# A graph network's four layers on one core: diagonal weights built first in a group, and destination rows by a reversed running copy and a direct load

## The chip, the core and the metric

The kernel runs on one core of a Trainium2 chip. The core has a matmul engine (TensorE, PE), VectorE (DVE), ScalarE (ACT), GpSimd (POOL) and SyncE (SP); here SP and GpSimd only issue DMAs. The time is the device time of one execution in microseconds (us).

## What is computed

A graph of N = 100000 nodes with 96 features and E = 25000 edges, sorted by destination, goes through four layers, each with a residual and a layer norm: three graph convolutions (`conv1` to `conv3`), a graph attention layer (`gat`), a message layer with batch norms over all nodes and all edges, and two hops of neighbour means. Cut to what matters here:

```
x = layernorm(x + gcn3(relu(gcn2(relu(gcn1(x))))))
x = layernorm(x + tanh(segment_softmax_sum(h[src], alpha) + bias))       # h = x @ W
# message layer, row = src, col = dst
node = batchnorm(relu(x @ W_node + b))                                   # all nodes
edge = batchnorm(relu(edge_attr @ W_edge + b))
msg  = batchnorm(relu(concat(x[row], x[col], edge) @ W_msg + b))
x = layernorm(x + node + segment_sum(msg, col))
x = layernorm(x + 0.5 * hop1 + 0.5 * hop2)
```

## The kernel before

**Slots and representatives.** The edges fill 25088 slots, 196 tiles of 128. Sorted by destination, the edges of one node stand side by side. A node with edges has one slot, its last, as representative (`isrep` is 1 there), and its features live in that slot's row of the tables `T[1]` to `T[5]`. The other slots of a node hold rows that nobody reads. Nodes without edges go through a dense chain of their own (`dense1`, `dense2`, `source3`, `final`), which runs beside some of the passes. `keepT` (8 bits) tells for each slot whether it has the destination of the slot before it. A sum over a node's edges is a running sum along the slots on VectorE, `tensor_tensor_scan(keep, data)`, state = keep x state + data (L369).

**Groups and turns.** A pass goes over the slots in groups of `TG` = 4 tiles, 512 slots (`GW`). `NJ` = 7 groups make a turn (i), `NI` = 7 turns make a pass: 49 groups. Each of the seven groups has its own ring slot (`ringG[:, j]`, `ringS[:, j]`, `ringO[:, j]`); the loop over j is written out and the loop over i is a hardware loop.

**A convolution pass** (`conv_dve`, `conv_pe`, `conv_act`, `conv_sp`; `first_*` for conv1). For a group j:

- SP loads `ringS` (and `ringG`, where the pass has `m`); GpSimd gathers `ringG` by four indirect DMAs in the others.
- VectorE builds four diagonal tiles `Wd` for group j+2 (`build_W`, L358) and ScalarE four `Dg` (`diag`, L498; L655 in conv1). Both have two buffers, so both wait for the segment products of group j.
- TensorE transposes and weights the rows by a product with the diagonal tiles (`seg`, L466 and L468), one group ahead; VectorE scans (`scan_group`, L369); TensorE multiplies by the weight matrix (`rows_`, L479).
- In the group j, ScalarE does the tail of j (relu, or tanh for gat), then the root for the layer norm of j-1 (`root`, L515), then `diag` of j+2. VectorE does the scan of j, the residual and statistics of j-1 (`ln_sum`, L387 to L405), the scaling of j-2 (`ln_scale`, L412 and L416), then `build_W` of j+2. With a relu tail there is no norm.

An engine runs its list in order, so what stands first in the list and waits holds all behind it. `spread` puts the groups of conv2, conv3 and hop1 between the steps of the dense chain. conv1, gat and hop2 have none beside them.

**mlp** takes each slot's row of `T[4]` (`ringS`), transposes it on TensorE (L916), VectorE copies it out of PSUM to `ndt(j % 4)[:, 0]` (L944), TensorE multiplies it with the node weights (L923), ScalarE takes relu and the sums (L954, L957) to `ndt[:, 1]`, and SP stores both halves to `NDT` (L889). Four buffers go round.

**msg** works out the messages. GpSimd gathers the source rows to `ringG` and, by a second list `gr_i` (the representative of each slot), the destination rows to `ringS`, both from `T[4]`: eight indirect DMAs for a group (`gather_pool`, L330). TensorE transposes both (`turned`, L1039, L1041) and multiplies the edge attributes (L1042). VectorE takes the sources out (L1110, signal `y`), ScalarE the destinations (L1080, `xdT`) and the edge features (L1081, `heT`, signal `th`). TensorE forms the message with three products for each tile (`message`, L1052 to L1054, signal `cv`). ScalarE takes relu and square (L1090, L1092), VectorE adds both up (L1118, L1120) and later scans. TensorE does `turned` of the next group and the transpose of the message (`seg`, L1062) behind `message`. The four steps of one group have single buffers.

After msg come `join`, `source3`, `hop1` and `hop2`; hop2 gathers four tiles and scatters four for each group on GpSimd. The passes are split by barriers over all engines.

Of the kernel before, what the change touches and what calls it, by code (L numbers as in the profile page):

```python
# [46 lines left out]
def build(nc, a):  # L47
# [5 lines left out]
    with ExitStack() as ctx:  # L53
# [68 lines left out]
        gr_i = sb("gr_i", [P, ET + TI], I32)  # L122
# [21 lines left out]
        keepT = sb("keepT", [P, EP], U8)  # L144
# [263 lines left out]
        def ln_scale(p, i, j):  # L408
            dve = nc.vector
            b, g = j % 2, i * NJ + j  # L410
            dve.wait_ge(S("sq"), at(p, "sq", g + 1))
            dve.reciprocal(sdv[:, b], sdv[:, b]).then_inc(S("rc"), 1)  # L412
            dve.wait_ge(S("rc"), at(p, "rc", g + 1))
            dve.wait_ge(S(f"o{j}"), at(p, f"o{j}", i * 16))
            for t in range(TG):
                ins = dve.tensor_scalar(ringO[:, j, t], yb[:, b, t], mv[:, b, t, 0:1], sdv[:, b, t:t + 1],  # L416
                                        ALU.subtract, ALU.mult)
            ins.then_inc(S("out"), 1)

# [71 lines left out]
        def conv_act(p):  # L491
# [26 lines left out]
            with act.Fori(0, NI) as i:  # L518
                def group(j):
                    tail(i, j)  # L520
                    if ln and j:
                        root(i, j - 1)
                    if p["own"] and j + 2 < NJ:
                        diag(i, j + 2)
                if p["own"]:
                    diag(i, 0)
                    diag(i, 1)
                spread(p["beside"], i, p["dense_act"], group)
                if ln:
                    root(i, NJ - 1)  # L530
# [117 lines left out]
        def first_act(p):  # L648
# [9 lines left out]
            with act.Fori(0, NI) as i:  # L658
                diag(i, 0)
                diag(i, 1)  # L660
                for j in range(NJ):
                    g = i * NJ + j
# [9 lines left out]
                    if j + 2 < NJ:  # L672
                        diag(i, j + 2)

        def first_dve(p):
# [26 lines left out]
            with dve.Fori(0, NI) as i:  # L702
                build_W(p, i, 0, p["w"])
                build_W(p, i, 1, p["w"])
                for j in range(NJ):
                    scan_group(p, i, j)
                    if j:
                        side2(i, j - 1)
                    if j + 2 < NJ:
                        build_W(p, i, j + 2, p["w"])  # L710
# [157 lines left out]

        def mlp_sp(p):
            sp = nc.sync  # L870

            def load_mask_row(i, j):
# [4 lines left out]
                             LINE[2:3].rearrange("r (g e) -> g r e", e=GW)[i * NJ + j]).then_inc(S(f"m{j}"), 16)  # L877
            for j in range(NJ):
                load_group(dict(p, m=None), sp, 0, j)

            def turn(i, last):
                load_mask_row(i, 0)
                load_mask_row(i, 1)
                for j in range(NJ):
# [4 lines left out]
                    sp.dma_start(NDT[i * NJ + j], ndt(j % NB)).then_inc(S(f"o{j}"), 16)  # L889
                    if not last:  # L890
                        load_group(dict(p, m=None), sp, i + 1, j)
            with sp.Fori(0, NI - 1) as i:
                turn(i, False)
            turn(NI - 1, True)
# [38 lines left out]
        def mlp_dve(p):  # L933
            dve = nc.vector
            with dve.Fori(0, NI) as i:
                for j in range(NJ):
# [7 lines left out]
                    dve.tensor_copy(ndt(j % NB)[:, 0], ps[0:D, DB + j % 2, 0:GW]).then_inc(S("y"), 1)  # L944
# [51 lines left out]
        xdT, heT = wc[0:D, GW:2 * GW], wc[0:D + 2, 2 * GW:3 * GW]  # L996
# [31 lines left out]
        def msg_pe(p):  # L1028
# [3 lines left out]
            def turned(i, j):  # L1032
                g = i * NJ + j
                pe.wait_ge(S(f"g{j}"), at(p, f"g{j}", (i + 1) * (16 * TG * 2)))
# [5 lines left out]
                for t in range(TG):  # L1040
                    pe.transpose(ps[0:D, DB + 1, t * P:(t + 1) * P], ringS[:, j, t], ident[:])  # L1041
                pe.matmul(ps[0:D + 2, DB + 2, 0:GW], WE[:], aux[:, j], start=True, stop=True).then_inc(S("D"), 1)  # L1042

            def message(i, j):
# [3 lines left out]
                pe.wait_ge(S("u"), at(p, "u", before(i, j)))  # L1048
                for t in range(TG):
# [3 lines left out]
                    pe.matmul(o, xdT[:, e], WM[:, 1], start=False, stop=False)  # L1053
# [19 lines left out]
        def msg_act(p):  # L1073
            act = nc.scalar

            def evict(i, j):
# [3 lines left out]
                act.activation(xdT, ps[0:D, DB + 1, 0:GW], ACT.Copy)  # L1080
# [665 lines left out]
        def beside(name, first, m):  # L1746
# [15 lines left out]
        add_pass("gat", ln_sig + "D th", NJ, slots=(0, 1, 1, 0, 1), kind="conv", m=GX, s=T[3], own=True,  # L1762
                 w=wE, W=W["G"], tail="tanh", out=T[4])
        add_pass("mlp", "seg y cv th out", slots=(0, 1, 1, 0, 1), kind="mlp", s=T[4])
        add_pass("msg", "D seg z cv y th u sq out", NJ, GS, slots=(2 * TG, 1, 0, 1, 1), kind="msg",
                 gather=(gx_i, gr_i), ngather=2)
# [9 lines left out]
        def prepare_sp():  # L1776
# [54 lines left out]
            sp.dma_start(keepT[:], KEEP.rearrange("(o e) -> o e", o=1).to_broadcast([P, EP])).then_inc(sem("lined"), 16)  # L1831
            sp.wait_ge(sem("lined"), m + 16)

        def prepare_dve():
            dve = nc.vector
            for t, v in ((ones, 1.0), (onesr, 1.0), (one, 1.0), (zero, 0.0), (WE, 0.0), (mb2, 0.0),
                         (zT, 1.0), (gs_i, 0), (gd_i, 0), (gi_i, 0), (gx_i, 0), (gr_i, 0), (gn_i, 0), (go_i, N), (tabs, 0.0)):
# [5 lines left out]
            link(dve, "dve", dve.memset(wh[D:D + 1], 1.0))  # L1843
            link(dve, "dve", dve.memset(w1[D:D + 1], 1.0))
# [48 lines left out]
            L(dve.tensor_copy(gr_i[:, 0:ET], repf[:]))  # L1893
# [237 lines left out]
        def _(pool):  # L2131
# [18 lines left out]
            gather_pool(PQ["msg"], (ringG, ringS), (T[4], T[4]))  # L2150
# [176 lines left out]
```

## Time and profile before

| | us |
|---|---|
| median of 3 runs | 6216.61 (6210.91 to 6233.72) |
| the profiled execution | 6220.6 |
| its span | 6218.8 |

| engine | busy us | share of the span |
|---|---|---|
| PE | 4080.5 | 66% |
| DVE | 2954.3 | 48% |
| POOL | 2267.7 | 36% |
| ACT | 2219.7 | 36% |

A stage is a stretch between barriers, and none of them has the limit of the whole. So the profile is read by stretch: who is busy in it, at what granted TensorE clock (1.00 is 2.4 GHz, 0.50 is 1.2 GHz), and what the engines wait for. A row of the timeline gives start, duration, engine and line, and in brackets how long the engine was idle before and who ended that.

### The profile page before, as it was taken

Reading aid. Unit: us, or ns where it says so; the run is one execution under the profiler, and the core shown is the slowest. Engines: PE = TensorE matmul, PEld = TensorE weight load, DVE = VectorE, ACT = ScalarE, POOL = GpSimd, SP = SyncE. Lnnn points to the kernel's source line nnn. Section 1 sums busy time; section 2 is a strip of 40 time slices with the busy share of each in tenths; the row PEclk is TensorE's granted clock in tenths of the full one; section 3 lists DMA queues with packets and bytes.
Section 4 is the critical chain, followed back from the end, with each engine's and each line's share of the span. In section 5 each row is a group of like instructions: output and inputs, shape, how many; then the busy total and the mean of one; then the engine's idle time right before and its main releaser. Section 6 shows DMA issues by size and latency. Waiting matters only on the chain. (4 is left out here: it accounts for less than half of the span.)

```text
span 6218.8 us, 90693 instructions
## 1 busy us (share of the span) xinstructions
PE 4080.5 (66%) x22724; PEld 3107.2 (50%) x22724; DVE 2954.3 (48%) x9962; ACT 2219.7 (36%) x4947; POOL 2267.7 (36%) x2356
## 2 busy tenths in 40 slices
PE   4158778788777777786015555878568888896332
PEld 1035455566666555554015542656556666675332
DVE  1035555554555676765555542322343444445554
ACT  3135565543455555554004443222002333342000
POOL 3757677200443322301730001777000333202777
PEclk9999899999899888898556666676667888897555
DMA  1023566554444444433422235222344433345442
GB/s 43 2 68 90 138 164 166 150 134 122 110 119 106 118 121 113 122 88 94 114 68 62 67 85 145 78 80 77 101 116 118 123 114 113 109 140 115 69 72 55
DMA packets 1007874, 635.89 MB, mean 102 GB/s; under 512 B 861796, under 2 KB 947091, under 8 KB 1007625
## 3 DMA queue, kind: packets, MB, share of 16 engines
q1 hardware_dynamic: 932488, 539.64, 31.6%
q0 software_dynamic: 75264, 95.01, 7.5%
q14 instruction: 92, 0.75, 0.0%
q8 instruction: 30, 0.49, 0.0%
HBM read 315.91 MB, written 320.33 MB: 102 GB/s over the span
## 5 line engine op out<-in xcount | busy, mean ns | idle before, releaser
L330 POOL DMA_INDIRECT ringG<-T,stg x980 | 944.4, 964 | 3046.4 <-DVE stg L339 2753.0
L466 PE MATMUL ps<-Wd,ringG 128*96 128x128 f32 x1960 | 438.1, 343 | 688.8 <-issue 248.6
L466 PEld LDWEIGHTS ps<-Wd,ringG 128*96 128x96 f32 x1960 | 337.8, 213 | 757.9 <-issue 748.7
L369 DVE TENSOR_TENSOR_SCAN zT<-keepT,zT,ps 96x512 f32<-96x512 f32 x343 | 436.1, 1271 | 432.2 <-PE ps L466 216.1
L515 ACT ACTIVATE sdv<-mv,epsc 128x4 f32<-128x4 f32 x196 | 58.3, 297 | 939.3 <-DVE mv L405 938.6
L1658 PE MATMUL ps<-AN,wh 97*125 97x128 f32 (+1 forms) x2016 | 386.1, 272 | 0.0
L1657 PE MATMUL ps<-cent,w 96*125 96x128 f32 (+1 forms) x2016 | 386.0, 272 | 0.0
L1695 DVE TENSOR_REDUCE dss<-wq 125x4 f32<-125x384 f32 (+1 forms) x252 | 139.3, 553 | 517.1 <-ACT wq L1678 517.1
L1436 PE MATMUL ps<-cent,wx 96*125 96x128 f32 x1600 | 338.7, 295 | 37.7 <-DVE wh L1506 37.1
L1515 DVE TENSOR_TENSOR wq<-wq,wc 125x384 f32<-125x384 f32 x200 | 104.0, 557 | 487.2 <-ACT wq L1481 486.8
L1201 POOL DMA_INDIRECT ringG<-TN,stg x196 | 191.5, 977 | 387.8 <-DVE stg L339 311.7
L1437 PE MATMUL ps<-W3C,wh 97*125 97x128 f32 x1600 | 329.1, 289 | 0.0
L1428 PE MATMUL ps<-wx,W 96*96 96x500 f32 x400 | 194.7, 610 | 181.5 <-DMA wx<-in_xT 181.5
L1436 PEld LDWEIGHTS ps<-cent,wx 96*125 96x125 f32 x1600 | 263.7, 206 | 100.0 <-DVE wh L1506 98.7
L1657 PEld LDWEIGHTS ps<-cent,w 96*125 96x125 f32 (+1 forms) x2016 | 302.7, 187 | 17.3 <-issue 17.3
L1651 PE MATMUL ps<-w,WN 96*96 96x500 f32 (+1 forms) x504 | 290.8, 721 | 16.9 <-DMA w<-X2L 9.4
L1658 PEld LDWEIGHTS ps<-AN,wh 97*125 97x125 f32 (+1 forms) x2016 | 299.9, 187 | 0.0
L468 PE MATMUL ps<-Dg,ringS 128*96 128x128 f32 x1176 | 281.6, 330 | 0.0
L1458 PE MATMUL ps<-w,WN 97*96 97x500 f32 x400 | 211.1, 654 | 98.8 <-DVE w L1522 98.6
L358 DVE TENSOR_SCALAR Wd<-ident,wE 128x128 f32<-128x128 f32 x1176 | 253.2, 285 | 20.5 <-issue 18.4
L1437 PEld LDWEIGHTS ps<-W3C,wh 97*125 97x125 f32 x1600 | 261.7, 205 | 0.0
L1432 PE MATMUL ps<-wh,W 96*96 96x500 f32 x400 | 202.8, 631 | 85.2 <-ACT wh L1467 85.2
(347 smaller groups left out, 10035.4 us busy)
## 6 DMA issues: line engine op xcount, KB each, us to landing
ringS<-T SPq DMA_DIRECT2D x294, 192.0 KB
T<-ringO SPq DMA_DIRECT2D x245, 192.0 KB, 2.2
wx<-in_xT SPq DMA_DIRECT2D x200, 187.5 KB, 5.5
T<-wc SPq DMA_DIRECT2D x200, 187.5 KB
T<-wq SPq DMA_DIRECT2D x200, 187.5 KB
X2T<-w SPq DMA_DIRECT2D x200, 187.5 KB
w<-X2T SPq DMA_DIRECT2D x200, 187.5 KB, 2.4
out_x<-wc SPq DMA_DIRECT2D x200, 187.5 KB
```

The lines of the kernel that those rows point to most:

```text
L330: pool.indirect_dma_start(ring[:, j, t, :], None, table, bass.IndirectOffsetOnAxis(ap=stg[:, k, TG * j + t:TG * j + t + 1], axis=0)).then_ ...
L358: ins = dve.tensor_scalar(Wd[:, j % 2, t], ident[:], w[:, ds(tile, 1)], None, ALU.mult)
L369: dve.tensor_tensor_scan(zT[0:D, b], keepT[0:D, ds(g * GW, GW)], ps[0:D, ZB + b], last, ALU.mult, ALU.add).then_inc(S("z"), 1)
L466: ins = pe.matmul(o, ringG[:, j, t], Wd[:, b, t], start=True, stop=not p["own"])
L468: ins = pe.matmul(o, ringS[:, j, t], Dg[:, b, t], start=False, stop=True)
L1432: pe.matmul(bank(p, c), W["2"][0:D, 0:D], cols(wh, p, c), start=True, stop=True).then_inc(R("p2"), 1)
L1436: pe.matmul(o, part(wx, p, c, q), cent[:], start=True, stop=False)
L1437: ins = pe.matmul(o, part(wh, p, c, q, D + 1), W3C[:], start=False, stop=True)
L1458: pe.matmul(bank(p, c), WN[:], cols(w2, p, c, D + 1), start=True, stop=True).then_inc(R("pn"), 1)
L1651: pe.matmul(bank(p, c), WN[0:D], cols(w2, p, c), start=True, stop=True).then_inc(R("pn"), 1)
L1657: pe.matmul(o, part(w2, p, c, q), cent[:], start=True, stop=False)
L1658: ins = pe.matmul(o, part(wh, p, c, q, D + 1), AN[:], start=False, stop=True)
```

## The change

1. In all convolution passes `build_W` of j+2 comes straight after the scan in VectorE's group, and `diag` of j+2 first in ScalarE's group.
2. gat multiplies the norm's factor by `isrep`, so that all rows of `T[4]` but the representatives' are zero.
3. mlp goes over the groups from the last to the first. In place of the copy out of PSUM VectorE runs a reversed scan with the keep mask of the next slot, which carries the representative's row down to all slots of its node. SP's and VectorE's loops over i are written out.
4. msg no longer gathers destination rows; SP loads `NDT[g][:, 0]`, already transposed, straight to one of four buffers `xdT_of(j)`, three groups ahead. The list `gr_i`, four transposes and an eviction go.

```diff
@@ ln_scale
+            if p["tail"] == "tanh":
+                dve.tensor_tensor(sdv[:, b], sdv[:, b], isrep[:, ds(g * TG, TG)], ALU.mult).then_inc(S("u"), 1)
+                dve.wait_ge(S("u"), at(p, "u", g + 1))
@@ conv_dve
                 def group(j):
                     scan_group(p, i, j)
+                    if j + 2 < NJ:
+                        build_W(p, i, j + 2, p["w"])
...
-                    if j + 2 < NJ:
-                        build_W(p, i, j + 2, p["w"])
@@ conv_act
                 def group(j):
+                    if p["own"] and j + 2 < NJ:
+                        diag(i, j + 2)
                     tail(i, j)
                     if ln and j:
                         root(i, j - 1)
-                    if p["own"] and j + 2 < NJ:
-                        diag(i, j + 2)
@@ first_act, first_dve: the same two moves
...
+        def down(i, j):
+            return (NI - 1 - i) * NJ + NJ - 1 - j
@@ mlp_sp
+            def load_rows(i, j):
+                sp.dma_start(ringS[:, j], table_rows(T[4], down(i, j))).then_inc(S(f"s{j}"), 16)
...
-                    sp.dma_start(NDT[i * NJ + j], ndt(j % NB)).then_inc(S(f"o{j}"), 16)
+                    sp.dma_start(NDT[down(i, j)], ndt(j % NB)).then_inc(S(f"o{j}"), 16)
...
-            with sp.Fori(0, NI - 1) as i:
-                turn(i, False)
-            turn(NI - 1, True)
+            for i in range(NI):
+                turn(i, i == NI - 1)
@@ mlp_dve
-            with dve.Fori(0, NI) as i:
+            link(dve, "dve", dve.memset(ndt((NJ - 1) % NB)[:, 0], 0.0))
+            for i in range(NI):
...
-                    dve.tensor_copy(ndt(j % NB)[:, 0], ps[0:D, DB + j % 2, 0:GW]).then_inc(S("y"), 1)
+                    dve.wait_ge(S("y"), at(p, "y", g))
+                    after = ndt((j - 1) % NB if j else (NJ - 1) % NB)[:, 0, 0:1]
+                    dve.tensor_tensor_scan(ndt(j % NB)[:, 0, ::-1], keepT[0:D, ds(down(i, j) * GW + 1, GW)][:, ::-1],
+                                           ps[0:D, DB + j % 2, 0:GW][:, ::-1], after,
+                                           ALU.mult, ALU.add).then_inc(S("y"), 1)
@@ msg
+        def xdT_of(j):
+            return w1[0:D, j % 4 * GW:(j % 4 + 1) * GW]
...
+            def load_ends(i, j):
+                sp.dma_start(xdT_of(j), NDT[i * NJ + j][:, 0]).then_inc(S(f"s{j}"), 16)
             for j in range(NJ):
                 load(0, j)
+                if j < 3:
+                    load_ends(0, j)
...
                     if not last:
                         load(i + 1, j)
+                    sp.wait_ge(S("cv"), at(p, "cv", g + 1))
+                    sp.nop(nofuse=True)
+                    if j + 3 < NJ:
+                        load_ends(i, j + 3)
+                    elif not last:
+                        load_ends(i + 1, j + 3 - NJ)
@@ msg_pe
-                pe.wait_ge(S(f"g{j}"), at(p, f"g{j}", (i + 1) * (16 * TG * 2)))
+                pe.wait_ge(S(f"g{j}"), at(p, f"g{j}", (i + 1) * (16 * TG)))
...
-                for t in range(TG):
-                    pe.transpose(ps[0:D, DB + 1, t * P:(t + 1) * P], ringS[:, j, t], ident[:])
...
+                pe.wait_ge(S(f"s{j}"), at(p, f"s{j}", (i + 1) * 16))
...
-                    pe.matmul(o, xdT[:, e], WM[:, 1], start=False, stop=False)
+                    pe.matmul(o, xdT_of(j)[:, e], WM[:, 1], start=False, stop=False)
@@ msg_act
-                act.activation(xdT, ps[0:D, DB + 1, 0:GW], ACT.Copy)
@@ gathers
-            gather_pool(PQ["msg"], (ringG, ringS), (T[4], T[4]))
+            gather_pool(PQ["msg"], (ringG,), (T[4],))
```

`keepT` gets eight more columns of zeros, and the preparation no longer builds `gr_i`.

## Rows read from the trace of the kernel before

**Rows 1.** Busy us of PE, PEld, DVE, ACT, POOL; clock, DMA share, GB/s.

```profile
1575.00:1990.00 415.00, 311.04 (x2095) 254.54 (x2096) 225.04 (x747) 206.91 (x519) 185.61 (x196) 0.95 0.44 116
1990.00:2920.00 930.00, 712.41 (x4223) 533.45 (x4222) 623.43 (x2469) 506.96 (x1143) 186.57 (x196) 0.89 0.40 108
3240.00:3686.00 446.00, 237.24 (x1176) 226.43 (x1176) 235.58 (x923) 200.67 (x370) 0.00 (x0) 0.66 0.25 63
3686.00:3850.00 164.00, 101.05 (x294) 47.63 (x294) 33.65 (x49) 73.41 (x196) 0.00 (x0) 0.74 0.66 179
3862.00:4376.00 514.00, 407.69 (x1862) 309.36 (x1862) 146.97 (x224) 102.51 (x196) 377.29 (x392) 0.69 0.27 76
5686.00:6218.00 532.00, 177.95 (x784) 163.75 (x784) 269.17 (x1011) 14.57 (x49) 385.24 (x392) 0.54 0.42 69
```

**Rows 2.** Timeline in msg: start, us, engine, line, operation, idle before.

```profile
3884.73 0.49 ACT L1090 ACTIVATE ringO<-ps 128x384 f32<-128x384 f32 x1 [5.61 <-PE ps L1054]
...
4007.41 0.69 DVE L1110 COPY wq<-ps 96x512 f32<-96x512 f32 x1 [1.10 <-PE ps L1042]
...
4008.39 0.49 PE L1052 MATMUL ps<-WM,wq 96*128 96x128 f32 x2 [0.59 <-ACT wc L1081]
...
4008.72 0.94 POOL L330 DMA_INDIRECT ringS<-T,stg  x1 [0.30 <-issue]
...
4011.52 0.49 ACT L1090 ACTIVATE ringO<-ps 128x384 f32<-128x384 f32 x1 [3.19 <-PE ps L1054]
...
4012.61 0.55 DVE L1120 TENSOR_TENSOR acc<-acc,yb 128x384 f32<-128x384 f32 x1
```

**Rows 3.** Waits in gat: total us, times, longest us.

```profile
PE ps L466 <- ACT Dg L498: 152.0, 36, 9.7
```

**Rows 4.** Timeline in gat, one group in the middle of a turn.

```profile
3407.66 0.86 DVE L358 TENSOR_SCALAR Wd<-ident,wE 128x128 f32<-128x128 f32 x4
...
3411.79 1.28 DVE L369 TENSOR_TENSOR_SCAN zT<-keepT,zT,ps 96x512 f32<-96x512 f32 x1 [3.27 <-PE ps L468]
3413.28 1.28 ACT L511 ACT_TABLE_LOAD   x1 [5.76 <-PE ps L479]
...
3415.10 0.56 DVE L387 TENSOR_TENSOR yb<-yb,ringS 128x384 f32<-128x384 f32 x1 [2.03 <-ACT yb L511]
...
3416.59 1.26 ACT L498 ACTIVATE Dg<-ident,wS 128x128 f32<-128x128 f32 x4
3416.83 0.14 DVE L412 RECIPROCAL sdv<-sdv 128x4 f32<-128x4 f32 x1
3417.01 1.05 DVE L416 TENSOR_SCALAR ringO<-yb,mv,sdv 128x96 f32<-128x96 f32 x4
...
3418.10 0.71 PE L466 MATMUL ps<-Wd,ringG 128*96 128x128 f32 x2 [4.91 <-ACT Dg L498]
```

**Rows 5.** Timeline of DVE in gat: the scans that bound one turn and its end.

```profile
3437.93 1.27 DVE L369 TENSOR_TENSOR_SCAN zT<-keepT,zT,ps 96x512 f32<-96x512 f32 x1 [3.30 <-PE ps L468]
...
3483.91 1.28 DVE L369 TENSOR_TENSOR_SCAN zT<-keepT,zT,ps 96x512 f32<-96x512 f32 x1 [4.05 <-PE ps L468]
...
3499.97 1.28 DVE L369 TENSOR_TENSOR_SCAN zT<-keepT,zT,ps 96x512 f32<-96x512 f32 x1 [3.69 <-PE ps L468]
```

**Rows 6.** Timeline in conv2: three waits behind ScalarE.

```profile
1663.18 0.37 DVE L1518 RECIPROCAL drs<-dsd 125x4 f32<-125x4 f32 x2 [0.96 <-ACT dsd L1484]
...
1679.75 0.43 PE L466 MATMUL ps<-Wd,ringG 128*96 128x128 f32 x2 [1.08 <-ACT Dg L498]
...
1687.09 1.92 PE L1432 MATMUL ps<-wh,W 96*96 96x500 f32 x4 [1.06 <-ACT wh L1467]
```

**Rows 7.** Timeline in mlp: VectorE's copy.

```profile
3773.61 0.69 DVE L944 COPY wq<-ps 96x512 f32<-96x512 f32 x1 [1.81 <-DMA NDT<-wq]
```

**Rows 8.** Line 727, other scans: ns shortest, median, longest; first, last start.

```profile
L727 DVE TENSOR_TENSOR_SCAN rv<-keepB,rv x6: 395/410/426, 3193.2 to 3223.6; 128x128 f32<-128x128 f32 x3, 68x128 f32<-68x128 f32 x3
...
L727 DVE TENSOR_TENSOR_SCAN rv<-keepF,rv x2: 395/410/425, 3218.7 to 3219.1; 128x128 f32<-128x128 f32 x1, 68x128 f32<-68x128 f32 x1
```

More of the change, by code:

```diff
@@ L121, in build @@
         gx_i = sb("gx_i", [P, ET + TI], I32)
-        gr_i = sb("gr_i", [P, ET + TI], I32)
         gn_i = sb("gn_i", [P, ET + TI], I32)
@@ L143, in build @@
         keep_b = sb("keep_b", [P, 2, P], U8)
-        keepT = sb("keepT", [P, EP], U8)
+        keepT = sb("keepT", [P, EP + 8], U8)
         ringG = sb("ringG", [P, NJ, TG, D])
@@ L661, in first_act @@
                 for j in range(NJ):
+                    if j + 2 < NJ:
+                        diag(i, j + 2)
                     g = i * NJ + j
@@ L671, in first_act @@
                     act.activation(ringO[:, j], rows_bank(j), ACT.Relu).then_inc(S("out"), 1)
-                    if j + 2 < NJ:
-                        diag(i, j + 2)
         def first_dve(p):
@@ L706, in first_dve @@
                     scan_group(p, i, j)
+                    if j + 2 < NJ:
+                        build_W(p, i, j + 2, p["w"])
                     if j:
                         side2(i, j - 1)
-                    if j + 2 < NJ:
-                        build_W(p, i, j + 2, p["w"])
                     side1(i, j)
@@ L876, in load_mask_row @@
                 sp.dma_start(x2_rows(j, slice(D, D + 1)),
-                             LINE[2:3].rearrange("r (g e) -> g r e", e=GW)[i * NJ + j]).then_inc(S(f"m{j}"), 16)
+                             LINE[2:3].rearrange("r (g e) -> g r e", e=GW)[down(i, j)]).then_inc(S(f"m{j}"), 16)
             for j in range(NJ):
-                load_group(dict(p, m=None), sp, 0, j)
+                load_rows(0, j)
             def turn(i, last):
@@ L888, in turn @@
                     sp.nop(nofuse=True)
-                    sp.dma_start(NDT[i * NJ + j], ndt(j % NB)).then_inc(S(f"o{j}"), 16)
+                    sp.dma_start(NDT[down(i, j)], ndt(j % NB)).then_inc(S(f"o{j}"), 16)
                     if not last:
-                        load_group(dict(p, m=None), sp, i + 1, j)
-            with sp.Fori(0, NI - 1) as i:
-                turn(i, False)
-            turn(NI - 1, True)
+                        load_rows(i + 1, j)
+            for i in range(NI):
+                turn(i, i == NI - 1)
             for j in range(NJ):
@@ L993, in emlp_act @@
                                           accum_out=stE[:, 1, ds(g, 1)]).then_inc(S("out"), 1)
-        xdT, heT = wc[0:D, GW:2 * GW], wc[0:D + 2, 2 * GW:3 * GW]
+        heT = wc[0:D + 2, 2 * GW:3 * GW]
+        def xdT_of(j):
+            return w1[0:D, j % 4 * GW:(j % 4 + 1) * GW]
         def xsT_of(j):
@@ L1761, in build @@
         add_pass("att", "y out", 0, GS, slots=(TG, 0, 1, 0, 1), kind="att", gather=(gx_i,), s=T[3])
-        add_pass("gat", ln_sig + "D th", NJ, slots=(0, 1, 1, 0, 1), kind="conv", m=GX, s=T[3], own=True,
+        add_pass("gat", ln_sig + "D th u", NJ, slots=(0, 1, 1, 0, 1), kind="conv", m=GX, s=T[3], own=True,
                  w=wE, W=W["G"], tail="tanh", out=T[4])
         add_pass("mlp", "seg y cv th out", slots=(0, 1, 1, 0, 1), kind="mlp", s=T[4])
-        add_pass("msg", "D seg z cv y th u sq out", NJ, GS, slots=(2 * TG, 1, 0, 1, 1), kind="msg",
-                 gather=(gx_i, gr_i), ngather=2)
+        add_pass("msg", "D seg z cv y th u sq out", NJ, GS, slots=(TG, 1, 1, 1, 1), kind="msg",
+                 gather=(gx_i,))
         add_pass("join", "cv y st mv sq rc out", slots=(0, 1, 1, 1, 1), kind="join", tail="copy")
@@ L1830, in prepare_sp @@
             sp.wait_ge(sem("lined"), m)
-            sp.dma_start(keepT[:], KEEP.rearrange("(o e) -> o e", o=1).to_broadcast([P, EP])).then_inc(sem("lined"), 16)
+            sp.dma_start(keepT[:, 0:EP], KEEP.rearrange("(o e) -> o e", o=1).to_broadcast([P, EP])).then_inc(sem("lined"), 16)
             sp.wait_ge(sem("lined"), m + 16)
@@ L1836, in prepare_dve @@
             for t, v in ((ones, 1.0), (onesr, 1.0), (one, 1.0), (zero, 0.0), (WE, 0.0), (mb2, 0.0),
-                         (zT, 1.0), (gs_i, 0), (gd_i, 0), (gi_i, 0), (gx_i, 0), (gr_i, 0), (gn_i, 0), (go_i, N), (tabs, 0.0)):
+                         (zT, 1.0), (gs_i, 0), (gd_i, 0), (gi_i, 0), (gx_i, 0), (gn_i, 0), (go_i, N), (tabs, 0.0)):
                 link(dve, "dve", dve.memset(t[:], v))
@@ L1843, in prepare_dve @@
             link(dve, "dve", dve.memset(wh[D:D + 1], 1.0))
+            link(dve, "dve", dve.memset(keepT[:, EP:EP + 8], 0))
             link(dve, "dve", dve.memset(w1[D:D + 1], 1.0))
@@ L1892, in prepare_dve @@
             to_cols_dve(isrep)
-            L(dve.tensor_copy(gr_i[:, 0:ET], repf[:]))
             L(dve.tensor_scalar(tmp[1][:], tmp[1][:], float(N), None, ALU.subtract))
```

## The prediction

> **What bounds the kernel now.** I first read the busy times by stage. No engine fills the whole span, and the stages stand one behind the other between barriers, so each has its own limit. The stages that the change touches are in [rows 1]: conv2 (with the dense chain beside it), conv3 (the same), gat, mlp, msg and, at the end, hop2.
>
> In msg GpSimd is the limit. It issues 392 gathers, eight for a group of 512 slots. One takes 0.94 us and the next starts 0.30 us later with nothing to wait for [rows 2]: 8 x 1.25 = 10.0 us for a group, and 514 us / 49 groups = 10.5 us is what the stage takes. TensorE, VectorE and ScalarE wait for the landings.
>
> In gat no engine is the limit (VectorE is busy for 236 of 446 us, TensorE for 237): it is a chain of waits. TensorE waited 152.0 us in 36 places for the diagonal tiles Dg of ScalarE [rows 3]. The timeline shows why [rows 4]: ScalarE starts its tanh table load when the rows of group j are there (3413.28), then comes tanh, a second table load, the root of group j-1, and only then the four Dg of group j+2 (3416.59, 1.26 us). TensorE starts the segment products of j+2 at 3418.10, after 4.91 us of idling. A turn of seven groups lasts from 3437.93 to 3499.97, 62.0 us, and of those the turn's end takes 3483.91 to 3499.97, 16.1 us [rows 5].
>
> conv2 holds TensorE at 311 of 415 us. In each turn TensorE waits about 1 us at three places where ScalarE's Dg work lies ahead of what is waited for: at 1663.18 VectorE waits 0.96 us for a root that is behind Dg, at 1679.75 TensorE waits 1.08 us for Dg itself, and at 1687.09 it waits 1.06 us for an eviction behind Dg and a table load [rows 6]. hop2 is GpSimd again: 392 indirect DMAs in 532 us [rows 1].
>
> **The change part by part.**
>
> *Dg first in ScalarE's group (conv1, conv2, conv3, gat).* Nothing is added or removed; four instructions of 0.31 us each move ahead of the group's tail and root. Their only wait is for the segment products of group j, which TensorE issued one group before. So the move adds no wait that could hold what is queued behind (tail, root, the dense chain's steps). In conv1 Dg already follows the last eviction of the group before, with the same neighbours on both sides; only the turn's start differs. I take 0.
>
> *Wd first in VectorE's group (all convs).* The scan ahead of it waits for the same segment products, so this adds no wait either. It pushes the layer norm of the group back by 0.86 us [rows 4] and brings Wd forward by the same or more. VectorE's sum is unchanged.
>
> *gat.* With Dg and Wd ready early, the segment products of j+2 need only the scan of group j, and the next to come late is VectorE's own queue. Its sum for a group from [rows 4]: scan 1.28, Wd 0.86, from the residual sum to the reciprocal 1.73 (3415.10 to 3416.83), reciprocal to scaling 0.18, scaling 1.05: 5.10 us. The new product of sdv with isrep (128x4) and its wait are like the reciprocal with its wait, 0.18 more (bounds 0.1 and 0.3): 5.28 us. ScalarE needs 3413.28 to 3417.85, 4.57 us, and then the wait for `out`; TensorE's mean is 237/49 = 4.8 us at the present mixed clock. Both are under 5.28, so I take VectorE as the bound. A turn is then: first step scan and Wd 2.1, second step without scaling 2.1 + 1.73 = 3.9, four steps of 5.28 = 21.1, and the turn's end, whose chain (two tanh, two roots, first weights, first products) keeps its form, 16.1 less about 1 for Wd and Dg out of the way: 15.0. Sum 42.1 us against 62.0: 19.9 x 7 = 139 us less. Bounds: 100 (steps of 6.7) and 150.
>
> *conv2.* The three waits of [rows 6] go: 0.96 + 1.08 + 1.06 = 3.1 us x 7 turns = 22 us less (bounds 0, if TensorE's next wait takes them back, and 35). *conv3.* There is no tail on ScalarE, only the root, which waits for VectorE; Dg moves into that wait, but the statistics come 0.86 us later because of Wd. The difference, 1.26 - 0.86 = 0.4 us, for 49 groups is 20 us at most and 0 at least; I take 5, as most groups there hide it under TensorE (712 of 930 us busy [rows 1]). hop1 has no Dg and no norm; hop2 stays with GpSimd: 0.
>
> *msg.* Four of eight gathers go: GpSimd needs 5.0 us for a group. Gone as well are four transposes on TensorE and one eviction on ScalarE. Added is one load of 192 KB on SP's queue, issued three groups ahead, behind the stores and behind a wait for `cv` of the same group that the scan before it has implied. Behind it are only the next group's stores. So it is hidden: three groups are over 15 us. If that cover were gone, the issue and landing of a load would stand in each group, at most the 3 to 5 us that the gathers give back. Next to come late is the chain of one group. From [rows 2], at 2.4 GHz: first message product 4008.39 to ScalarE's relu at 4011.52, 3.13 us; relu start to the second sum of VectorE 1.09, the sum 0.55, the eviction 0.69 and its signal about 0.15: 2.5 us. Together 5.6 us, over the 5.0 of GpSimd. ScalarE's part of it (102.5/49 = 2.1 us for four instructions, of which one goes) is shorter. At 1.2 GHz the product phase is 5.61 - 3.19 = 2.4 us longer [rows 2], and the products between (one transposed group, the edge product) up to twice the 2.5 us: 8.1 to 10.5, middle 9.3 us. The granted clock was 0.69 here, a mix of the two levels of 1.2 and 2.4 GHz, with TensorE waiting for a landing in nearly each group, and 0.95 in conv2, where its gaps are about 1 us [rows 1, 6]; the new chain leaves it gaps of some tenths, so I take nine groups in ten at the high level: 0.9 x 5.6 + 0.1 x 9.3 = 6.0 us. 49 x 6.0 = 294, with 12 us for the first landing and 5 for the end 311 us, against 514: 203 us less. Bounds 120 and 235 (GpSimd's 5.0 with the ends).
>
> The Trainium skill (TensorE: Matmul & The Clock Gate, A second HAM failure mode) says that short idles of TensorE between groups can make its clock swing between the two levels although it is mostly at work. In this trace msg swings (0.69) with long waits and conv2 with short ones does not (0.95). By that page the message stage would stay mixed, which is the first rival below.
>
> *mlp.* VectorE's copy of 0.69 us becomes a reversed scan over 512 columns, which I price by the forward one, 1.28 us: 0.6 us more. VectorE is busy for 34 of 164 us there, and waits for the landing of stores [rows 7]; four buffers go round. Lower bound 0.6/4 = 0.15 us for each of 49 groups (only the ring's round trip grows), upper 0.6: 7 to 28 us; I take 14. Each scan waits for the one before it, but 1.3 us is far from the 3.35 us of a group. That direction costs nothing I take from [rows 8]: scans with keepB run backwards, those with keepF forwards, and both take 395 to 426 ns. Writing out the seven turns in the SP and VectorE programs I take at 0, no row shows otherwise (bounds -5 and +10).
>
> [...]
>
> Preparation loses one small copy and one memset and gains one: 0. **Sum:** -139 - 22 - 5 - 203 + 14 = -355 us. The profiled execution took 6220.6 us, 4 above the median of 6216.6 and inside its spread; 6220.6 - 355 = 5866, rounded to 5865.
>
> **The rivals.**
>
> 1. *The low clock holds in msg.* For it: 0.69 now, and the chain alternates between products and evictions. Against: the gaps left are some tenths of a us. Price: groups of 9.3 us, 49 x 9.3 + 17 = 473, only 41 less: 5866 + 162 = 6028. Chance 0.12.
>
> 2. *gat is held by ScalarE's two table loads* [rows 4]: if tanh, loads, root and Dg don't overlap with the wait for `out`, a step is about 4.57 + 2.9 (the statistics and scaling in line) = 7.5 instead of 5.28. Four long steps x 2.2 x 7 = 62: 5928. For it: ScalarE is in line with VectorE twice in each group. Against: root and tanh belong to different groups. Chance 0.10.
>
> [...] Chance 0.05.
>
> 4. *Slower than before:* in mlp the scans are one chain on VectorE, so with a reversed 8-bit keep operand on a slow path the chain becomes the stage's bound. It decides from 3.35 us for a scan, and eats the whole gain of 369 us from 3.35 + 369/49 = 10.9 us; at 12 us the kernel takes 6270. [rows 8] speak against a factor of eight. Chance 0.02.
>
> 5. *The order is changed but not the time in conv2, and gat gains by Wd alone*: if ScalarE reaches Dg late in any case, 22 and some 60 us go: 5948. Against: its wait is over one group earlier. Chance 0.03.
>
> **How the numbers follow.** The forecast as worked out, with its own bounds (5790 to 5960), has 0.68. With rivals 2, 3 and 5, which all end under 5960, 0.86 is held by 5790 to 5960; reaching to 5990 takes in msg at its lower bound in part and leaves out rival 1 and rival 4. The range is 5790 to 5990. A measurement of this kernel can tell about 0.5%, 31 us, from no change. All cases but rival 4 end more than that below 6217: faster 0.96, same 0.02 (several steps at their worst bounds at once), slower 0.02.
>
> **What would show it.** After: msg some 310 us long with GpSimd idle for a part of each turn and a granted clock over 0.85; no TensorE wait for Dg in gat, scans there 5.3 us apart, the stage about 307 us; conv2 near 393; in mlp scans of 1.3 us and a stage near 178 us. The prediction is wrong if msg's clock stays at 0.7, if scans in mlp take over 2 us, or if in gat a new wait on ScalarE's tanh takes the place of Dg.

## The result and the profile after

The changed kernel takes 5866.62 us (median of 4 runs, 5859.98 to 5875.39), the kernel before, run beside it, 6220.89 us. The ratio is 0.943, with a 95% interval of 0.9407 to 0.9454. The profiled execution has a span of 5873.6 us, against 6218.8 before. I cut both spans at the first or last instructions of the same kind and compared the stretches:

| stretch | before | after | change | forecast |
|---|---|---|---|---|
| start to conv1 | 1187.3 | 1193.1 | +6 | 0 |
| conv1 and conv2 | 800 | 783 | -17 | -22 |
| conv3 | 944 | 933 | -10 | -5 |
| attention weights | 316.8 | 316.2 | 0 | 0 |
| gat, first tanh to mlp's first transpose | 443.6 | 283.2 | -160 | -139 |
| mlp and what follows to the barrier | 159.7 | 158.0 | -2 | +14 |
| msg | 518.5 | 364.0 | -154 | -203 |
| msg's end to the last instruction | 1839.7 | 1832.8 | -7 | 0 |

The changes are taken before rounding. The dense chain runs across the end of conv2, so the split between the second and the third row is good to about 1 us; their sum, 1743.5 us before and 1716.6 after, has sharp ends. The rest of the span's -345 us is rounding and the short stretches between. The windows by stage, with the columns of [rows 1], for conv2, conv3, gat, mlp, msg and hop2 after:

```profile
1580.00:1978.00 398.00, 320.30 (x2089) 266.78 (x2090) 223.94 (x747) 207.89 (x519) 185.91 (x196) 0.90 0.45 120
1978.00:2899.00 921.00, 710.69 (x4230) 531.42 (x4228) 622.60 (x2469) 505.88 (x1142) 186.69 (x196) 0.89 0.41 109
3219.00:3504.00 285.00, 172.43 (x1176) 161.25 (x1176) 236.51 (x972) 201.66 (x370) 0.00 (x0) 0.78 0.38 98
3509.00:3667.00 158.00, 96.91 (x294) 45.95 (x294) 62.51 (x49) 73.34 (x196) 0.00 (x0) 0.76 0.67 182
3677.00:4041.00 364.00, 310.82 (x1682) 245.59 (x1682) 141.29 (x214) 78.92 (x147) 188.41 (x196) 0.79 0.37 108
5338.00:5873.00 535.00, 178.45 (x784) 165.02 (x784) 265.00 (x1011) 14.57 (x49) 389.45 (x392) 0.56 0.42 69
```

In gat VectorE now works 237 of 285 us, so it is close to being the limit. The wait of [rows 3] has fallen from 152.0 us to 16.8. TensorE's other wait for weights, for Wd at the turns' ends, is as it was (47.9 us in 5 places before). The second line is new: before, no wait of TensorE for ScalarE's tanh stood in the list. Waits in gat after (total us, times, longest us):

```profile
PE ps L468 <- DVE Wd L357: 47.7, 6, 8.1
PEld ps L481 <- ACT yb L513: 44.4, 21, 3.4
...
PE ps L468 <- ACT Dg L500: 16.8, 21, 1.1
```

VectorE's scans of one turn answer to [rows 5], and two steps between them show what the queue holds:

```profile
3304.98 1.28 DVE L368 TENSOR_TENSOR_SCAN zT<-keepT,zT,ps 96x512 f32<-96x512 f32 x1 [3.70 <-PE ps L470]
3307.15 1.28 DVE L368 TENSOR_TENSOR_SCAN zT<-keepT,zT,ps 96x512 f32<-96x512 f32 x1
3311.00 1.28 DVE L368 TENSOR_TENSOR_SCAN zT<-keepT,zT,ps 96x512 f32<-96x512 f32 x1
3316.23 1.27 DVE L368 TENSOR_TENSOR_SCAN zT<-keepT,zT,ps 96x512 f32<-96x512 f32 x1
3321.33 1.27 DVE L368 TENSOR_TENSOR_SCAN zT<-keepT,zT,ps 96x512 f32<-96x512 f32 x1
3322.52 0.84 DVE L357 TENSOR_SCALAR Wd<-ident,wE 128x128 f32<-128x128 f32 x4
...
3325.27 0.16 DVE L414 TENSOR_TENSOR sdv<-sdv,isrep 128x4 f32<-128x4 f32 x1
3325.47 1.05 DVE L418 TENSOR_SCALAR ringO<-yb,mv,sdv 128x96 f32<-128x96 f32 x4
3326.44 1.27 DVE L368 TENSOR_TENSOR_SCAN zT<-keepT,zT,ps 96x512 f32<-96x512 f32 x1
3330.76 1.27 DVE L368 TENSOR_TENSOR_SCAN zT<-keepT,zT,ps 96x512 f32<-96x512 f32 x1
3345.68 1.28 DVE L368 TENSOR_TENSOR_SCAN zT<-keepT,zT,ps 96x512 f32<-96x512 f32 x1 [3.70 <-PE ps L470]
```

The turn is 40.7 us: steps of 2.17, 3.85, 5.23, 5.10, 5.11 and 4.32, and an end of 14.92. No idle time stands before the scans inside it, so VectorE's queue sets the steps, and the new wait for the tanh lies beside the path.

In msg the groups are not 6.0 us but mostly 7.2. ScalarE's relu marks them (timeline, one relu for each group; the last step goes over the end of a turn):

```profile
3759.99 0.49 ACT L1116 ACTIVATE ringO<-ps 128x384 f32<-128x384 f32 x1 [5.22 <-PE ps L1081]
3767.20 0.49 ACT L1116 ACTIVATE ringO<-ps 128x384 f32<-128x384 f32 x1 [5.30 <-PE ps L1081]
3774.41 0.49 ACT L1116 ACTIVATE ringO<-ps 128x384 f32<-128x384 f32 x1 [5.30 <-PE ps L1081]
3780.03 0.49 ACT L1116 ACTIVATE ringO<-ps 128x384 f32<-128x384 f32 x1 [3.71 <-PE ps L1081]
3787.24 0.49 ACT L1116 ACTIVATE ringO<-ps 128x384 f32<-128x384 f32 x1 [5.30 <-PE ps L1081]
3797.16 0.49 ACT L1116 ACTIVATE ringO<-ps 128x384 f32<-128x384 f32 x1 [6.24 <-PE ps L1081]
```

Of the 42 steps between relus inside the turns, 15 took 5.6 us, one 6.0 and 26 about 7.2 or more (279.6 us together). The six steps over a turn's end took 8.4 to 11.7 us, 58.0 together: there the transposes of the next turn's first group are queued behind the last message, and TensorE waits for their copy out of PSUM (1.28 us at 3791.49).

TensorE's timeline in the same stretch shows both clocks. The first product phase below starts at 0.46 us a pair and goes on at 0.64, the low level. The transposes and the edge product behind it (L1067, L1068) have the same times as in groups whose product phase is fast. The second product phase runs at 0.39 throughout:

```profile
3762.47 0.46 PE L1079 MATMUL ps<-WM,wq 96*128 96x128 f32 x2 [0.62 <-DVE wq L1136]
3763.43 0.64 PE L1079 MATMUL ps<-WM,wq 96*128 96x128 f32 x2
3764.71 0.64 PE L1079 MATMUL ps<-WM,wq 96*128 96x128 f32 x2
...
3766.85 0.60 PE L1067 MATMUL ps<-ident,ringG 128*96 128x128 f32 x4
3767.38 1.09 PE L1068 MATMUL ps<-aux,WE 6*98 6x512 f32 x2
...
3776.93 0.46 PE L1079 MATMUL ps<-WM,wq 96*128 96x128 f32 x2 [0.67 <-DVE wq L1136]
3777.67 0.39 PE L1079 MATMUL ps<-WM,wq 96*128 96x128 f32 x2
3778.34 0.39 PE L1079 MATMUL ps<-WM,wq 96*128 96x128 f32 x2
```

The step at the high level, 3774.41 to 3780.03, is 5.62 us, as forecast (5.6). In mlp the reversed scan takes the time of a forward one (groups of lines, mean ns behind the comma):

```profile
L955 DVE TENSOR_TENSOR_SCAN wq<-keepT,wc,ps 96x512 f32<-96x512 uint8 x21 | 26.8, 1276 | 21.0 <-DMA NDT<-wq 14.1 <-PE ps L924 6.6
```

### The profile page after: what moved, and what is told of

Read it like the earlier page. It is cut to its first block and busy times, and to the rows that moved or that the text cites. A ratio compares the mean times of both kernels' runs of the same rounds, so it can differ in the third digit from the quotient of the medians.

```text
span 5873.6 us, 89940 instructions
## 1 busy us (share of the span) xinstructions
PE 3921.1 (67%) x22528; PEld 2988.2 (51%) x22528; DVE 2972.0 (51%) x9995; ACT 2196.1 (37%) x4898; POOL 2082.3 (35%) x2160
## 5 line engine op out<-in xcount | busy, mean ns | idle before, releaser
L468 PE MATMUL ps<-Wd,ringG 128*96 128x128 f32 x1960 | 409.9, 326 | 542.9 <-issue 250.6
L468 PEld LDWEIGHTS ps<-Wd,ringG 128*96 128x96 f32 x1960 | 318.5, 202 | 604.1 <-issue 604.1
L1462 PE MATMUL ps<-cent,wx 96*125 96x128 f32 x1600 | 351.4, 305 | 39.2 <-DVE wh L1532 38.4
L1463 PE MATMUL ps<-W3C,wh 97*125 97x128 f32 x1600 | 341.8, 298 | 0.0
L1462 PEld LDWEIGHTS ps<-cent,wx 96*125 96x125 f32 x1600 | 276.2, 215 | 103.2 <-DVE wh L1532 101.5
L1463 PEld LDWEIGHTS ps<-W3C,wh 97*125 97x125 f32 x1600 | 273.8, 214 | 0.0
L470 PE MATMUL ps<-Dg,ringS 128*96 128x128 f32 x1176 | 252.5, 301 | 0.0
```

What stands on the lines that cost most here:

```text
L468: ins = pe.matmul(o, ringG[:, j, t], Wd[:, b, t], start=True, stop=not p["own"])
L470: ins = pe.matmul(o, ringS[:, j, t], Dg[:, b, t], start=False, stop=True)
L1462: pe.matmul(o, part(wx, p, c, q), cent[:], start=True, stop=False)
L1463: ins = pe.matmul(o, part(wh, p, c, q, D + 1), W3C[:], start=False, stop=True)
```

## The experiments

### The two halves of the change

**Only the two moves**, in the kernel before:

```diff
                     scan_group(p, i, j)
+                    build_W(p, i, j + 2, p["w"])
...
-                    build_W(p, i, j + 2, p["w"])
@@ conv_act
+                        diag(i, j + 2)
                     tail(i, j)
```

> Only the two moves (Wd and Dg first in their groups) in the kernel before. Theory (the parts are independent): conv1 to conv3 and gat give what they gave in the whole change, 27 us in the three convolutions and about 160 us in gat, and a few us more in gat since the product with isrep (0.16 us for each of 49 groups, 8 us) is not there; msg stays at 518. 6219 - 27 - 160 - 8 = 6024, ratio 0.969. Rival (gat owed part of its gain to something else in the change, such as the written-out loops or the table's other layout): gat loses clearly less than 160 and the time is over 6060.

Measured: 6016.27 us, ratio 0.9682 (0.9659 to 0.9704). gat lasts 271.7 us, 172 less than before and 11.5 less than in the whole change. The three convolutions to the attention weights lose 33 us, msg is 514. The moves alone carry all of gat's gain, and the product with `isrep` costs 11.5 / 49 = 0.23 us a group (in all eight kernels with both moves and the product gat lasts 283.1 to 284.2 us).

**Only the destination rows**, the whole change with both moves undone:

> The whole change with both moves undone: only isrep, the reversed scan and the direct load. Theory: msg 364 us as in the whole change, mlp 158, gat and the convolutions as before; the isrep product stands in gat's chain of waits at 0.16 to 0.2 us a group, 8 to 10 us. 6219 - 154 - 2 + 9 - 7 (the stages behind msg ran 7 us less) = 6065, ratio 0.975. Rival (msg's clock was lifted or lowered by how hot or busy the stages before it ran): msg differs from 364 by over 15 us.

Measured: 6037.1 us, ratio 0.9706 (0.969 to 0.9722). msg is 378.0 us at a clock of 0.75 in the profiled execution (the longest of the four, 6059.11), mlp 158.3. gat was expected 9 us longer and is 15 us shorter, 428.6, with 142.2 us of waiting for Dg and a clock of 0.69 against 0.66. The halves save 201 and 180 us, together 31 more than the whole change (351 by this kernel before). Of that 26.5 us stand in gat: the product costs 11.5 with the moves and went with a gain of 15 without them. Why the product helps there wasn't tried. The stage of msg is 14 us longer than in the whole change, just inside the 15 us beyond which the rival was to hold; a kernel below with the same instructions in msg has the same length (375.9).

**Only Dg first**, and **only Wd first**:

```diff
@@ conv_act, first_act: the first kernel
+                        diag(i, j + 2)
                     tail(i, j)
@@ conv_dve, first_dve: the second kernel
                     scan_group(p, i, j)
+                        build_W(p, i, j + 2, p["w"])
```

> Only Dg first in ScalarE's group, in the kernel before; Wd stays last in VectorE's. Theory A (Dg was the late one, since it stood behind the table loads and the root; the wait for Dg was 152 us in gat): gat gives most of it, 110 to 130 of 160 us, as the segment products then wait for Wd behind the scaling of VectorE, whose queue is 5.1 us a group in any order; conv2 and conv3 give 20 to 30. About 6219 - 120 - 25 = 6074. Theory B (both stood in each other's way, so that either alone leaves the other as the next wait at nearly the same place): under 60 us in gat, total over 6140.

> Only Wd first in VectorE's group, in the kernel before; Dg stays behind tail and root. Theory A (Dg was the late one): almost nothing in gat (under 30 us; the wait for Dg stays near 150 us) and nothing in conv2, about 6200, ratio 0.995 to 1.0; the layer norm's statistics come 0.86 us later and its root with them, so Dg may even come later and gat be longer by up to 0.86 x 49 = 42 us. Theory of the prediction's last rival (gat gains by Wd alone): gat gives over 60 us, total under 6160.

Measured: Dg alone 6027.16 us, ratio 0.9692 (0.9676 to 0.9708); Wd alone 6235.89 us, 1.0035 (1.0019 to 1.0051), 18 us slower than before by the medians; its profiled execution, 6226.77, is the fastest of five. gat: 281.9 us with Dg, 443.2 with Wd, 271.7 with both. The convolutions to the attention weights: 32 us less with Dg, 8 more with Wd, 33 less with both. So Dg was the late one everywhere. The nine kernels that have both moves differ by 11 us in these stages, so neither the 8 us nor where the 18 us of Wd alone arise is shown. With Dg alone the next wait in gat is Wd behind the scaling; over the 47.9 us that stand at the turns' ends it is 35 us in 28 places (waits in gat):

```profile
PE ps L466 <- DVE Wd L358: 83.0, 33, 8.8
PEld ps L466 <- issue: 57.0, 7, 9.0
PEld ps L466 <- DVE Wd L358: 44.7, 28, 2.7
```

With Wd alone the wait for Dg is what it was in [rows 3]:

```profile
PE ps L466 <- ACT Dg L498: 151.9, 36, 9.7
```

My expectation had 110 to 130 us for Dg in gat; it is 162. Moving Wd as well gives 10 us more in gat: the order of VectorE's queue matters little where the queue itself is the limit.

### What bounded msg, before and after

**Eight gathers again**:

```diff
-            gather_pool(PQ["msg"], (ringG,), (T[4],))
+            gather_pool(PQ["msg"], (ringG, ringS), (T[4], T[4]))
```

> The whole change, but msg issues eight gathers a group again: the second four fetch the source rows once more into ringS, which nobody reads, and TensorE waits for all eight. Transposes and eviction stay away. Theory A (GpSimd's 8 x 1.25 us a group were msg's limit before, and their removal is the whole gain): msg goes from 364 back to 500 to 518, the kernel to 5867 + 145 = 6010. Rival (the transposes and the eviction that went were part of the path too): groups clearly under the old 10.5 us, msg under 470, kernel under 5975.

Measured: 6018.81 us, ratio 0.9678 (0.9661 to 0.9695); msg 514.7 us. Without a transpose or an eviction put back, the stage is within 4 us of before. GpSimd runs through, one gather every 1.25 us:

```profile
3861.35 0.94 POOL L329 DMA_INDIRECT ringS<-T,stg  x1 [0.30 <-issue]
3862.60 0.94 POOL L329 DMA_INDIRECT ringS<-T,stg  x1 [0.30 <-issue]
```

The granted clock was even lower than before, 0.59 in place of 0.69, and the stage did not get longer by it: TensorE waits for rows in any case.

**Fillers in TensorE's gap**, four transposes of the identity, then, in the second kernel, one (`range(1)`):

```diff
@@ msg_pe, behind seg(i, j)
+                for t in range(TG):
+                    pe.transpose(ps[:, DB + 1, t * P:(t + 1) * P], ident[:], ident[:])
```

> The whole change, and behind the transposes of the message in msg four more transposes of the identity into a bank that nobody reads, in the gap where TensorE waits for the copies out of PSUM. Theory A (that gap, 0.6 us or more in each group, is what lets the granted clock fall to 0.79): clock over 0.9, groups of 6.0 to 6.3 us in place of 7.2, msg about 315, kernel about 5820. Theory B (the clock does not hang on this gap): clock stays near 0.79, and the four transposes, 0.5 to 1 us a group, cost what of them is longer than the wait that they stand in: msg 364 to 400, kernel 5867 to 5900.

> As the run with four filler transposes, with one in place of four: it takes some 0.15 us of the 0.6 us gap. Theory A1 (any shortening of the gap helps in proportion): clock 0.81 to 0.86, msg 345 to 360, kernel 5850 to 5865. Theory A2 (a gap that stays near half a us lets the clock fall as before): clock 0.79, msg 360 to 370, kernel within 10 us of 5867. Theory A3 (what counts is that more is done in each group, little is enough): clock over 0.9, msg 305 to 320, kernel about 5817.

Measured: with four 5817.33 us, ratio 0.9351 (0.9334 to 0.9367), msg 306.9 us; with one 5830.53 us, 0.9373 (0.9345 to 0.9401), msg 328.1 us. Windows of msg, four fillers and then one:

```profile
3671.00:3977.00 306.00, 271.64 (x1878) 212.34 (x1878) 140.34 (x213) 79.00 (x147) 187.07 (x196) 0.96 0.44 128
```

```profile
3675.00:4003.00 328.00, 279.93 (x1731) 216.90 (x1731) 141.08 (x213) 78.99 (x147) 189.10 (x196) 0.89 0.44 120
```

Work that nobody needs makes the kernel 49 us faster (5866.62 - 5817.33), and TensorE is busy for 272 us in place of 311. The gap ahead of the product phase is shorter, with four fillers and then with one:

```profile
3856.07 0.46 PE L1079 MATMUL ps<-WM,wq 96*128 96x128 f32 x2 [0.19 <-DVE wq L1138]
```

```profile
3857.89 0.46 PE L1079 MATMUL ps<-WM,wq 96*128 96x128 f32 x2 [0.52 <-DVE wq L1138]
```

Inside the turns looked at it is 0.19 to 0.26 us with four fillers at 0.96, 0.43 to 0.56 with one at 0.89, and 0.55 to 0.67 without at 0.79. A single one, 0.27 us long, brings back 36 of the 57 us that msg has to give here (364.0 - 328.1 of 364.0 - 306.9), though it moves the gap by only a tenth of a us. None of the three ranges set ahead for it was met: 0.89 and 328.1 us lie between A1 and A3.

That the clock, and not the chain, was what msg lost time by is shown by the steps between ScalarE's relus. The fast step is 5.58 us with and without fillers; what grows is the number of groups that have it. Of the 42 steps inside turns 15 are fast without fillers, 37 with one, all 42 with four. The six steps over a turn's end take 58.0, 60.2 and 45.4 us, so one filler is nearly enough inside a turn, and four are better at its end. The fillers shorten the gap and add work to each group at once; which of the two the clock answers to isn't separated here. The four executions with one filler lie 33 us apart (5816.46 to 5849.54).

### The price of the reversed scan

```diff
-                    dve.tensor_tensor_scan(...)
+                    dve.tensor_copy(ndt(j % NB)[:, 0], ps[0:D, DB + j % 2, 0:GW]).then_inc(S("y"), 1)
```

> The whole change, but mlp's reversed scan is a plain copy again, with the loops still written out and in reversed order. Left out: the representative's row is not carried to the other slots, so the destination part of the messages is that of other rows. Theory of the prediction (the scan costs 14 us and written-out loops nothing; then something else must have given 16 us in mlp, as the stage did not grow): mlp 142 to 145 us. Rival (the scan costs nothing since VectorE waits for the landing of the stores, and loops nothing): mlp 157 to 160, kernel 5867 within 8 us. By either, msg stays at 364.

Measured: 5875.1 us, ratio 0.9448 (0.9424 to 0.9472); mlp 156.0 us against 158.0 with the scan. The scan's 0.6 us a group are hidden, and the written-out loops gave at most 4 us (159.7 - 156.0). msg, with the same instructions as in the whole change, was expected to stay at 364 us and took 375.9 at a clock of 0.76 in this profile (9 of 42 steps inside turns fast in place of 15), so the clock of this stage scatters between executions or with the data by some 12 us.

### A message stage that is pipelined

Three versions of msg, each on top of the one before. In the first, TensorE transposes the rows of j+1 ahead of the products of j, the message's own transposes come one group later, and VectorE copies out of PSUM before it sums:

```diff
@@ msg_pe
+                    if j + 1 < NJ:
+                        turned(i, j + 1)
                     message(i, j)
-                    if j + 1 < NJ:
-                        turned(i, j + 1)
-                    seg(i, j)
+                    if j:
+                        seg(i, j - 1)
+                seg(i, NJ - 1)
```

> The whole change with msg pipelined one group deeper: TensorE transposes the rows of group j+1 ahead of the products of j, and the transposes of message j-1 come behind the products of j; VectorE takes the copies out of PSUM before the sums and scans one group later; heT has two buffers. Theory (the group's chain, product phase, relu, square, sum, copy, is the limit, and it is now spread over two groups): TensorE has no wait over 0.3 us left, 2.4 GHz for most of the stage, 5.1 to 5.4 us a group with GpSimd's 5.0 as the floor, msg 270 to 290, kernel 5780 to 5800. Rival (the clock falls in any case): product phases at 1.2 GHz stay, groups of 6.5 us or more, msg over 335, kernel over 5840.

Measured: 5873.57 us, ratio 0.9453 (0.9433 to 0.9474), msg 359.4 us, no gain over the whole change. These are the rival's times (over 335 and 5840), but not for its reason: inside a turn most groups take 4.3 to 5.4 us, and the six steps over a turn's end take 18.6 to 21.3, since each turn waits for its rows. GpSimd's and then TensorE's timeline:

```profile
3871.97 0.94 POOL L329 DMA_INDIRECT ringG<-T,stg  x1 [13.99 <-DVE stg L338]
```

```profile
3881.23 1.08 PE L1068 MATMUL ps<-ident,ringG 128*96 128x128 f32 x4 [7.44 <-DMA ringG<-T,stg]
3882.25 2.02 PE L1069 MATMUL ps<-aux,WE 6*98 6x512 f32 x2
```

The indices of the next turn are staged behind the scan of group 4, and GpSimd is idle for 14 us; after the 7.44 us TensorE comes back at the low level (the edge product 2.02 us in place of 1.09). TensorE also waits 14.4 us in 15 places for the direct load. The second version stages earlier, and SP issues its loads ahead of the store:

```diff
@@ msg_dve, behind evict(i, j + 1)
+                    if j == HALF - 2:
+                        stage_after(p, i, 0)
+                    if j == NJ - 2:
+                        stage_after(p, i, 1)
```

> The pipelined msg of the run before it, with two orders changed: VectorE stages the indices of the next turn's gathers as soon as the rows of the half turn have landed and not after the scan, and SP issues the loads of a group ahead of the store that now comes one group later. Theory (in the pipelined form groups inside a turn took 5.1 us, but GpSimd stood idle for 14 us a turn for its indices and TensorE then waited 7.4 us for rows at the turn's start, where its clock fell, so a turn took 51 us): GpSimd runs through, a turn takes 7 x 5.1 + 4 to 6 for drain and fill, msg 285 to 300, kernel 5795 to 5815. Rival (GpSimd's idle time was harmless, and the fall of the clock at the turn's start is what costs): msg over 335, kernel over 5845.

Measured: 5824.75 us, ratio 0.9364 (0.9349 to 0.938), msg 311.3 us, between the theory's 285 to 300 and the rival's 335, and nearer to the theory. The wait for the direct load is gone, and the steps over a turn's end are 12.9 to 13.7 us. What is left stands at the turn's end, where a copy is queued behind two scans:

```profile
3797.53 1.08 PE L1073 MATMUL ps<-ident,ringG 128*96 128x128 f32 x4 [2.05 <-DVE wq L1144]
```

```profile
3752.00:3790.00 38.00, 35.50 (x216) 27.21 (x216) 17.88 (x28) 10.68 (x21) 26.41 (x28) 0.87 0.50 135
3790.00:3812.00 22.00, 19.50 (x86) 14.11 (x85) 8.65 (x12) 4.22 (x8) 15.45 (x16) 0.65 0.50 139
```

The third carries the pipeline over the turn's end and gives `heT` a third buffer (on ScalarE and VectorE the added line is `evict(i + 1, 0)`):

```diff
@@ msg_pe, msg_act, msg_dve
+                    elif not last:
+                        turned(i + 1, 0)
```

> The pipelined msg with early staging, now also carried over the end of a turn: rows of the next turn's first group are transposed and copied out ahead of the last message, heT has a third buffer for group 6. In the run before, five groups of a turn took 4.8 us each and the turn's end with the group behind it 22 us at a granted clock of 0.65, since TensorE waited 2.05 us for a copy queued behind two scans. Theory (that bubble is what lets the clock fall, and GpSimd's 28 x 1.25 = 35.0 us a turn is the floor): turns of 36 to 38 us, clock over 0.93, msg 265 to 285, kernel 5780 to 5800. Rival (the next wait, for the last relu or for rows, is long enough to keep the fall): turns of 42 us or more, msg over 300, kernel over 5812.

Measured: **5790.76 us**, ratio 0.9318 (0.9297 to 0.9339), msg 274.0 us, 76 us faster than the whole change and the best version. The window holds msg at a clock of 0.92, just under the 0.93 of the theory. GpSimd is busy for 192 of 280 us; with the 0.30 us between two gathers it needs 196 x 1.25 = 245 us. A turn takes 35.6 us on average (33.8 to 38.7), where its 28 gathers need 35.0, so msg is close to GpSimd's floor:

```profile
3655.00:3935.00 280.00, 249.85 (x1673) 195.05 (x1673) 146.79 (x238) 79.50 (x149) 191.63 (x196) 0.92 0.53 140
```

## Why the prediction was right, and where its terms were off

The sum, 355 us less, stands against 345 in the profiled executions and 354 by the medians (6220.89 - 5866.62). The parts were named rightly: the bound of gat, the gathers in msg, Dg in the convolutions. That the total came so near is luck: msg fell short by 49 us, and gat and mlp, both outside their own bounds, gave 21 and 16 us more than forecast.

- **gat** (-139, measured -160). The bound was named rightly: steps of 5.23, 5.10 and 5.11 us for the 5.28 of the sum, and an end of 14.92 for 15.0. Two sizes were off. I gave all four long steps the full queue, but groups 5 and 6 have no `Wd` to build, and the one step of this kind is 4.32 us. And the turn that I took for before, 62.0 us, was a short one: 443.6 / 7 = 63.4. Of the 21 us missed, 7 x (63.4 - 62.0) = 10 come from there and 7 x (42.1 - 40.7) = 10 from the steps. The bounds of 100 and 150 allowed for slower steps only.
- **Which move does it.** The last rival (gat by Wd alone) fell: Dg alone gives 162 us in gat, Wd alone nothing. The rival of the table loads fell too; ScalarE's group, table loads and Dg included, fits into steps of 5.1 us.
- **conv2 and conv3** (-22 and -5, measured -17 and -10, together -27 as forecast). That they gain by Dg is shown by the run with Dg alone (-32). Wd first was costed at nothing but for the 0.86 us by which conv3's statistics come later; alone it went with 8 us more in the convolutions, which that delay would explain, but which is within the scatter of these stages.
- **msg** (-203, measured -154). That GpSimd bounded the stage was right: eight gathers bring back 514.7 us. So was the chain at the high level, 5.62 us, and the direct load stayed hidden: TensorE has no wait for it in the list of msg after. Three terms failed. First the mix, nine groups in ten at the high level: I took it from conv2's 0.95, the clock was 0.79, and 15 of 42 steps inside the turns were fast. Then the size of a group at the low level: 7.2 us and not 9.3, since only the product phase runs low, and often not to its end, while transposes and edge product keep their fast times. And the turn's end had no term: its six steps took 58.0 us where the sum has 6 x 6.0 = 36. Of the 53 us missed (364 against 311; 49 by the change, as the stage before was 518.5 us and not 514), 279.6 - 42 x 6.0 = 28 stand inside the turns, 22 at their ends and 3 at the two ends of the stage. With every step inside the turns fast, as four fillers make them, the stage is still 306.9 us, 16 more than 49 x 5.6 + 17 = 291. The first rival is thus true in part: the clock did fall, and what it cost is 364.0 - 306.9 = 57 us and not the rival's 473 - 291 = 182, as it lasts for a part of a group only. Of the signs named ahead, msg's length (310 us) and clock (over 0.85) did not come. The Trainium skill (TensorE: Matmul & The Clock Gate, A second HAM failure mode) describes, for a bf16 kernel, an oscillation of the clock from short idles between groups of matmuls, with the throughput lost between bursts; this trace agrees, with idles of 0.62 us and pairs at 0.64 and 0.39 us in neighbouring groups.
- **mlp** (+14, measured -2). VectorE was idle before most scans, waiting for transposes and stores, and the ring of four hid the scan but for 2 us (158.0 against 156.0 with a copy), less than my lower bound of 7. That the stage grew by nothing leaves up to 4 us to the written-out loops, inside the bound of -5 set for them. The direction costs nothing, 1.276 us for 512 columns, so the rivals of a slow reversed scan fell.
- The stretches said to cost nothing moved by +6 at the start and -7 behind msg. The runs of the kernel before spread over 20 us, and the start was 1186.7 to 1190.0 in the eight experiments of the first two sets, so I read nothing into them.

## What to carry to other kernels

Before a weight tile or any other input of a later group is built, ask which of its engine's work it stands behind: moved ahead of a tail that waits for somebody else, it can take a whole chain out of the group, while the same move in VectorE's queue gave 10 us in gat once Dg was early, and nothing alone. When a bound is removed and TensorE's chain comes next, size it at both clock levels, give the end of a turn a term of its own, and look at the gaps that the new chain itself leaves; a cheap filler in such a gap tells within one run how much of the loss is clock (here 57 us of 364, with 12 to 14 us of scatter in the stage). And a deeper pipeline pays only once the slow step at the end of each turn, here index staging and a copy behind two scans, is moved as well.

## What was not expected of the hardware

One filler transpose of 0.27 us a group, ahead of a gap of 0.62 us, raised the granted clock of the stage from 0.79 to 0.89, and four raised it to 0.96. The same instructions of msg were granted 0.75, 0.76 and 0.79 in three kernels that differ only elsewhere or in their data, which is 14 us of time. A product of 0.16 us added to gat's queue went with 15 us less where the diagonal tiles were late, and cost 11.5 us where they were not; the first of these is not explained.
